# Last part of a two-layer attention and mixture-of-experts kernel: when the shared rows are added, how the last layer norm takes its root, and how many transfers carry the result

## The edit

PE adds the shared rows of tiles 0 to 7 into the eight banks at once, before the wait for the row loads; tiles 8 to 15 keep their place. DVE takes the statistics of two tiles before it goes on, and adds epsilon to both in one instruction. POOL's power is gone; ACT takes the square root, in a table of functions that it loads after it has started its row loads, and DVE takes the reciprocal and then the shift. SP sends the result two tiles at a time, in eight transfers.

```diff
 # SP
-            for g in range(B):
-                sp.wait_ge(y_norm.sem, (g + 1) * NT)
-                sp.dma_start(out[g].rearrange("(t p) c -> p t c", p=P), y_all[:, g * NT:(g + 1) * NT, :]).then_inc(y_out.sem, 16)
-            sp.wait_ge(y_out.sem, 16 * B)
+            for g in range(2 * B):
+                sp.wait_ge(y_norm.sem, 2 * g + 2)
+                rows = out[g // 2].rearrange("(t p) c -> p t c", p=P)[:, g % 2 * 2:g % 2 * 2 + 2, :]
+                sp.dma_start(rows, y_all[:, 2 * g:2 * g + 2, :]).then_inc(y_out.sem, 16)
+            sp.wait_ge(y_out.sem, 32 * B)
 # POOL
-            for t in range(0, TT, 2):
-                pool.wait_ge(y_var.sem, t + 2)
-                pool.tensor_tensor(out=rstd2[:, t:t + 2], in0=mv2[:, t:t + 2, 1], in1=neg_half[:].to_broadcast([P, 2]),
-                                   op=ALU.pow).then_inc(y_rstd.sem, 1)
 # ACT
-            load_table(3, ACT.Identity)
+            load_table(3, ACT.Sqrt)
+            def root(pair):
+                act.wait_ge(y_var.sem, pair + 1)
+                act.activation(rstd2[:, 2 * pair:2 * pair + 2], mv2[:, 2 * pair:2 * pair + 2, 1], ACT.Sqrt).then_inc(y_root.sem, 1)
+            root(0)
             for t in range(TT):
+                if t % 2 == 0 and t + 2 < TT:
+                    root(t // 2 + 1)
                 act.wait_ge(y_shift.sem, t // 2 + 1)
 # DVE
-            for t in range(TT):
-                dve.wait_ge(y_sum.sem, t + 1)
-                y_then(dve.bn_stats(out=stats2[:, t, :], in_=ps[:, t % 8, 0:C]))
-                y_then(dve.bn_aggr(out=mv2[:, t, :], in_=stats2[:, t, :]))
-                dve.tensor_scalar(out=mv2[:, t, 1:2], in0=mv2[:, t, 1:2], scalar1=EPS, scalar2=None,
+            for pair in range(TT // 2):
+                t = 2 * pair
+                for n in (t, t + 1):
+                    dve.wait_ge(y_sum.sem, n + 1)
+                    dve.bn_stats(out=stats2[:, n, :], in_=ps[:, n % 8, 0:C]).then_inc(y_step.sem, 1)
+                for n in (t, t + 1):
+                    dve.wait_ge(y_step.sem, 4 * pair + 1 + n - t)
+                    dve.bn_aggr(out=mv2[:, n, :], in_=stats2[:, n, :]).then_inc(y_step.sem, 1)
+                dve.wait_ge(y_step.sem, 4 * pair + 4)
+                dve.tensor_scalar(out=mv2[:, t:t + 2, 1], in0=mv2[:, t:t + 2, 1], scalar1=EPS, scalar2=None,
                                   op0=ALU.add).then_inc(y_var.sem, 1)
-                for pair in ([t // 2 - 1] if t % 2 and t >= 3 else []) + ([t // 2] if t == TT - 1 else []):
-                    dve.wait_ge(y_rstd.sem, pair + 1)
+                for done in ([pair - 1] if pair else []) + ([pair] if t == TT - 2 else []):
+                    dve.wait_ge(y_root.sem, done + 1)
+                    dve.reciprocal(rstd2[:, 2 * done:2 * done + 2], rstd2[:, 2 * done:2 * done + 2]).then_inc(y_rstd.sem, 1)
+                    dve.wait_ge(y_rstd.sem, done + 1)
 # PE
+            for t in range(8):
+                pe.matmul(ps[:, t, 0:C], ident[:], y_all[:, t, :], start=True, stop=False)
             for t in range(TT):
                 if t >= 8:
                     pe.wait_ge(y_norm.sem, t - 7)
-                pe.matmul(ps[:, t % 8, 0:C], ident[:], y_all[:, t, :], start=True, stop=False)
+                    pe.matmul(ps[:, t % 8, 0:C], ident[:], y_all[:, t, :], start=True, stop=False)
```

## What the kernel has to compute

```python
def _layernorm(x, axis=-1, eps=1e-05):
    m = jnp.mean(x, axis=axis, keepdims=True)
    v = jnp.var(x, axis=axis, keepdims=True)
    return (x - m) / jnp.sqrt(v + eps)

# _L1_ffn_ref: 16 experts of 176, two for each token, and a shared one of 352
topv, topi = jax.lax.top_k(scores, TOPK)
topv = topv / topv.sum(axis=-1, keepdims=True)
y0 = _mlp(xf, sw1, sw2, sw3)                 # shared
y  = y0 + sum(out_of_expert[e] * dw[:, e])   # two experts have a weight that is not 0

x = _layernorm(x + _L0_attn_ref(x, ...)); x = _layernorm(x + _L0_ffn_ref(x, ...))
x = _layernorm(x + _L1_attn_ref(x, ...))
x = _layernorm(x + _L1_ffn_ref(x, ...))      # the last part of the kernel
return x
```

## The kernel as it stood

| | us |
|---|---|
| median of three runs | 875.7 |
| lowest, highest | 873.67, 878.39 |
| profiled execution, its own time | 881.24 |
| span of the profiled execution | 879.2 |
| busy in the span: PE, PEld, DVE, ACT, POOL | 710.8, 523.3, 517.4, 442.3, 500.5 |
| mean granted clock of TensorE in the span | 0.891 |

### Its profile

How to read it: one execution, slowest core, us unless ns; L and a number is a source line. 1 busy time by engine, 2 the same in 40 slices (tenths; PEclk the granted TensorE clock), 3 DMA queues, 4 the chain that set the end, 5 groups by cost and what they waited for, 6 DMA issues and landing times.

```text
span 879.2 us, 13811 instructions
## 1 busy us (share of the span) xinstructions
PE 710.8 (81%) x4513; PEld 523.3 (60%) x4513; DVE 517.4 (59%) x1202; ACT 442.3 (50%) x919; POOL 500.5 (57%) x740
## 2 busy tenths in 40 slices
PE   6279888888888978789988978978967667999955
PEld 3256555565666967755645655645536556889844
DVE  3665666576366434665466565764436573899823
ACT  3255665555655464356665655445334412666402
POOL 5857778766678677645274364483383540355511
PEclk9599999899999998999989998888588678999968
DMA  4894444441350011726336326584256110344352
GB/s 158 218 254 123 138 131 118 149 110 50 92 90 1 1 61 48 145 52 198 83 116 196 74 59 211 130 187 125 82 167 155 50 62 11 109 149 155 125 200 95
DMA packets 55820, 102.81 MB, mean 117 GB/s; under 512 B 9732, under 2 KB 23816, under 8 KB 54632
## 3 DMA queue, kind: packets, MB, share of 16 engines
q1 hardware_dynamic: 42864, 73.09, 31.0%
q0 software_dynamic: 8416, 23.30, 9.1%
q10 hardware_dynamic: 4472, 5.54, 1.9%
HBM read 49.60 MB, written 45.01 MB: 108 GB/s over the span
## 4 chain that ended last, share of the span: by engine, by line
PE 46%; POOL 18%; DVE 12%; ACT 11%; issue 8%; DMA 3%; SPq 1%; ACTq 1%; DVEq 0%; POOLq 0%
PE ps L2020 6%; PE ps L1984 5%; PE ps L2417 4%; PE ps L2003 4%; PE ps L1868 4%; POOL fT L883 3%; PE ps L1889 3%; PE ps L2434 3%; POOL rstd L817 2%; DVE negmax L1463 2%; PE ps L1999 2%; POOL prob L833 2%; DMA den<-turned_o 2%; ACT prob L1131 2%; DVE den L1471 2%
## 5 line engine op out<-in xcount | busy, mean ns | idle before, releaser
L1463 DVE TENSOR_REDUCE negmax<-ps 128x2 fp32r<-128x512 f32 (+4 forms) x304 | 187.1, 626 | 147.3 <-PE ps L1984 143.9
L1984 PE MATMUL ps<-kT,qT 127*128 127x192 f32 (+5 forms) x512 | 163.5, 389 | 0.0
L1131 ACT ACTIVATE prob<-ps 128x512 f32<-128x512 f32 (+1 forms) x192 | 96.5, 524 | 104.9 <-PE ps L2003 103.3
L833 POOL TENSOR_SCALAR_AFFINE_SELECT prob<-prob 128x512 f32<-128x512 f32 (+1 forms) x192 | 113.7, 620 | 0.0
L1984 PEld LDWEIGHTS ps<-kT,qT 127*128 127x128 f32 (+1 forms) x512 | 100.5, 210 | 2.9
L2003 PE MATMUL ps<-qT,kT 128*128 128x512 f32 (+3 forms) x256 | 85.1, 383 | 18.0 <-ACT prob L1131 17.1
L1127 ACT ACTIVATE prob<-ps 128x384 f32<-128x384 f32 (+1 forms) x128 | 66.4, 543 | 54.1 <-PE ps L1999 52.4
L2020 PE MATMUL ps<-prob,v_aug 128*32 128x256 f32 (+4 forms) x1024 | 86.8, 449 | 7.8 <-POOL prob L833 7.8
L1001 POOL DMA_INDIRECT token_y<-ys_sb,y_row x47 | 45.1, 959 | 71.5 <-DVE ys_sb L1822 70.9
L2003 PEld LDWEIGHTS ps<-qT,kT 128*128 128x128 f32 x256 | 49.7, 211 | 57.8 <-ACT prob L1131 39.2
L1999 PE MATMUL ps<-qT,kT 128*128 128x384 f32 (+1 forms) x128 | 54.6, 429 | 20.8 <-ACT prob L1127 20.4
(11 more groups left out here) (235 smaller groups left out, 1645.2 us busy)
## 6 DMA issues: line engine op xcount, KB each, us to landing
stack_q<-hi_sb SPq DMA_DIRECT2D x16, 512.0 KB, 3.3
turned_o<-oT SPq DMA_DIRECT2D x32, 256.0 KB, 2.1
stack_k<-hi_sb SPq DMA_DIRECT2D x12, 512.0 KB, 3.9
qT<-stack_q SPq DMA_DIRECT2D x16, 384.0 KB, 4.7
qT<-stack_q SPq DMA_DIRECT2D x32, 192.0 KB, 4.5
kT<-stack_k SPq DMA_DIRECT2D x32, 192.0 KB, 4.9
xs_sb<-slot_x SPq DMA_DIRECT2D x47, 129.0 KB, 2.1
w_sb<-in_w POOLq DMA_DIRECT2D x16, 352.0 KB, 3.4
```

What stands on the lines that cost most here:

```text
L833: ins = pool.affine_select(out=sel, in_=sel, compare_op=ALU.is_ge, fill=0.0, base=base, pattern=[[0, GH], [sign, hi_q - lo_q]], channel_mu ...
L1131: act.activation(prob1[:, part % PROB_BUFS, i % GH, 0:cols], ps[:, 2 + n % 2, 0:cols], ACT.Exp, scale=SCALE).then_inc(exped[1].sem, 1)
L1463: dve.tensor_reduce(out=negmax[:, g % 2, t, j * m:(j + 1) * m], in_=ps[:, k % 2, 0:m * n].rearrange("p (h n) -> p h n", n=n), axis=AX.X, o ...
L1984: ins = pe.matmul(dst[:, jj, :], qT[l][r][0:RAW_ROWS[l], k if l == 0 else k % 2, t * P:(t + 1) * P], kT0[r][0:RAW_ROWS[0], k0:k0 + n] if l ...
```

## Forecast, written ahead of the run

Row loads set when the sums begin, the number of products when they end. Terms -3.0 + 0.4 - 0.8 = -3.4 us take the runs' median 875.7 to 872.3 us (-0.39%); 8-in-10 range 869.0 to 875.2.

## Timing with the edit

The changed kernel took 865.58 us (median of six runs, 855.67 to 869.40), the kernel before 877.05 beside it (six runs, 872.64 to 880.57). The profiled execution of the changed kernel took 861.04 us, with a span of 859.3 against 879.2. Outside the span some 0.3 us go too (2.04 us before, 1.74 now), for which no run shows the reason.

The account below looks back on a forecast made before the run.

Parts of the forecast that it names:

- Products: PE behind the row loads: 40 products instead of 47, seven fewer at full clock, 3.0 us saved.
- the 1.4 allowed for: PE's clock return after the first product: its timing could move either kernel 1.4 us down or 1.8 up.
- No new wait: DVE, ACT and PE in the last part: DVE keeps up, tile 8's bank is free 1.4 us early, table load costs nothing.
- The bank wait: Rival, chance 0.15: PE stands at tile 8 until tile 0 is normalised, losing all 3.0 us; time 875.3.
- the table loads: Rival, chance 0.05: ACT loads two tables per pair, 3.7 us against PE's 2.59, and becomes the bound; time 886.5.
- rivals two and three: PE waiting for banks at tile 8 (chance 0.15, 875.3 us); ACT bound by table loads (chance 0.05, 886.5 us).
- The tail up to the landing: After the last product: ACT's last four tiles start 0.38 us later, the last transfer lands 0.8 us sooner.
- 0.38 taken: Last product to ACT's last four tiles: +0.18 for an aggregate and some 0.20 for the reciprocal.
- -0.8 as taken: Last result transfer: 256 KB instead of 512 lands 0.8 us sooner; the other bound was 0.
- The gain of 0.3 us: Last transfer by the skill page: 256 KB take 2.6 us against the trace's 2.9, making the sum -2.9.
- POOL's 0.69 us goes, but it saves nothing: Tail: POOL's power ran while ACT normalised tiles 12 and 13, where the last pair's root, reciprocal and shift now run.

Follow-up runs that it names:

- first experiment: Kernel before with the last layer norm's root on ACT and reciprocal on DVE, none on POOL: 872.84 us against 873.32, ratio 0.9988.
- third: Changed kernel plus a small POOL addition after the last pair's statistics, which nothing reads: ratio to the kernel before 0.998; last product to end 9.98 us instead of 5.72.
- eight transfers alone: Kernel before with only the result sent in eight transfers of two tiles: last product to end of span 10.46 us, as before.
- four transfers: Changed kernel with the four result transfers of 512 KB put back: last product to end of span 6.49 us instead of 5.72.
- The first comparison: Changed kernel against the kernel before, six runs each: 865.58 us against 877.05, ratio 0.9863 [0.9814, 0.9913].
- the second: Changed kernel, no edit, measured again against the kernel before: 870.96 us (12 runs) against 873.68, ratio 0.9961 [0.9921, 1.0000].
- the first four experiments: Kernel before with root off POOL (0.9988) or early sums alone (0.9991); changed kernel with a POOL addition last (0.998) or sums in the old place (0.9976).
- the changed kernel once more: Changed kernel with no edit, run again against the kernel before: 870.96 us against 873.68, ratio 0.9961.

## Review

### Why the prediction was wrong, point by point

**Products: right.** Seven fewer, 3.0 us, hidden under the row loads, 0.43 us each (3.69 for eight; 5.38 in four other profiles, where part of them ran at half clock). The first products ran at 0.50 again. The clock returned 4.5 us after the first product instead of 6.2; but in the five other profiles with eight early sums it took from 2.9 to 6.2, and in the three others with the sums in their old place from 2.9 to 5.4, so the earlier return is not shown to be the change's doing and was luck in this sum. The stretch from first to last product went from 23.58 to 19.74, and to 19.03 the second time: 3.0 for the products, and 0.8 and 1.5 for the clock, the second a little more than the 1.4 allowed for. Over all profiles 47 products took 21.96 to 23.58 us, and 40 behind eight early sums 18.96 to 20.59.

**No new wait: right.** PE doesn't stop between tiles 7 and 9, the reciprocal takes 0.16 us (0.18 taken), the root 0.20, and the one table load lies at 826.91 under the row loads. The bank wait and the table loads, rivals two and three, didn't come.

**The tail up to the landing: right in size.** ACT's last four tiles start 1.19 us behind the last product, 0.2 more than before (0.38 taken; the two aggregates together take 0.30). The last transfer lands in 2.15 us, -0.8 as taken. By the Trainium skill (DMA: Bandwidth & Descriptors, Anatomy of one DMA), whose figures are for transfers started by GpSimd, the estimate was 2.6 us, 0.45 more than measured; the trace of before was the better guide. The gain of 0.3 us that the prediction worked out by that page set the page's 2.6 against the trace's 2.9; page against page it is 0.6.

**What failed is one sentence of the tail:** "POOL's 0.69 us goes, but it saves nothing". It looked at the power as work beside ACT, and took the end of the run for the landing of the last result plus a constant. In the trace of before the last result had landed at 874.6, and the span ended 4.6 us later, which the prediction did not ask about. POOL's drain ended it: at 878.9, 8.6 us behind POOL's last operation. Taking POOL out of the last part is worth 4.0 us by itself (first experiment) and costs 4.3 when undone by an idle addition (third). With the drain in place the transfer's 0.8 would have been worth nothing (eight transfers alone), with the drain gone it is 0.77 (four transfers). The sum, corrected, is -3.0 for the products and 5.72 - 10.46 = -4.7 for the end: -7.7, or -0.9%, where -3.4 stood; from the same 875.7 us that gives 868.0 instead of 872.3. The chain of waits on the page did not show it: it ends with ACT's last tile at 871.61.

**What the terms don't explain.** The median lies another 2.4 us below 868.0. The corrected sum gives a ratio of 0.991. The first comparison has 0.9863 with 0.9913 as its upper end, the second 0.9961 with 0.9921 as its lower end; the corrected sum lies between the two. If its terms hold, part of the first comparison's 1.4% was luck. In twelve profiles the row loads are issued anywhere from 825.84 to 837.27, with the same instructions ahead of them (but for the early sums, for which the row loads don't wait), and by over 10 us apart in two executions of the changed kernel. The runs on record add where this scatter goes along: over the 69 runs of the kernel before that stand beside the experiments, from 864.16 us (mean granted clock 0.910) to 884.22 (0.887), a straight line gives 7 us for 0.01 of the mean clock, at a correlation of -0.95. The first two profiles of the changed kernel fit it, 859.3 us at 0.910 and 869.3 at 0.901. Which of the two is the cause isn't shown. A range of 3 us on either side, from terms of the last 45 us alone, was too narrow for a comparison of six runs, whatever the terms.

**What stays open.** The times of the first four experiments, and of the changed kernel once more, show less than the terms do: 0.995, 0.997, 0.996, 0.995 and 0.991 were to come by the terms, and 0.9988, 0.9991, 0.998, 0.9976 and 0.9961 came. For the first and the last of the five the ratio by the terms lies just outside the measured interval; but all five miss on the same side, by some 2 to 4 us. The first comparison misses by as much on the other. If the scatter ahead of the row loads falls differently from program to program by that much, that would do it; one profile for each kernel can't show it.

### What to carry to other kernels

Ask of the last microseconds of a profile who ends them: the landing of the last transfer is the end only if every engine's list is over by then, and an engine that does one small thing late can hold the end by the drain behind it. So give the last work to engines whose drain is short, and read the view of the line where the block ends, not the chain alone. And before a sum of a few microseconds is set against a time, look at how far two executions of one program lie apart ahead of the place of the change.

### What the runs showed of the hardware

POOL's drain ends 8.57 to 8.59 us behind POOL's last instruction in all twelve profiles, whether that was a power of 0.69 us, an addition of 0.19 or the issue of a store; the drains of DVE and ACT at the same place ended within 0.06 us of their engine's last instruction. From the first product with loaded rows to the return of the clock 2.9 to 6.2 us passed in the ten profiles in which PE had stood still before it. The clock fell 5 us after the last sum in the changed kernel (826.4 to 831.5), and came back during 3.4 us of sums when these were made three times over.
